# A gated depool and FFN kernel: the index work of batches 4 to 7 and the flag test moved into the main loop, the selection matrix moved to ScalarE, and a reordered prologue

## What was changed

Index work is split in two groups of four batches (n = 0, 1). Group 0 is done in the prologue; the steps of group 1 (`one_hots`, `count`, `mask_counts`, `expand`, `merge_below`) are put behind halves 3 to 6 of the loop, and the flag test behind halves 8 and 10. `merge_below` adds `rows_below` into `own_rows`, so that `spread` of batches 2 to 7 is one product and no longer two. `make_pick` is two ScalarE activations and no longer one VectorE comparison. The low part of the bias is made on GpSimd and copied by ScalarE. Six of thirteen `keep_warm` products are gone, and the prologue has another order.

```diff
@@ ScalarE
+            def make_pick(b):
+                wait(act, "plug_mm", b + 1)
+                wait(act, "pick_done", b)
+                A.activation(apart[:], plug_ps[:], ACT.Square, bias=far_by).then_inc(s["apart_done"], 1)
+                wait(act, "apart_done", b + 1)
+                wait(act, "g_done", 2 * b - 2)
+                A.activation(pick[:, b % 2].rearrange("p j t -> p (j t)"), apart[:], ACT.Relu, bias=near_by, scale=-1.0
+                             ).then_inc(s["pick_done"], 1)
...
-            root1_half(0)
             dp_high(0)
             high1(2)
-            A.mul(b2_b, b2_b, tg[:, 1:2]).then_inc(s["b2_scaled"], 1)
+            make_pick(0)
+            root1_half(0)
+            act.wait_ge(s["bias_low"], 1)
+            act.wait_ge(s["bias_hi"], 1)
+            A.copy(bias_rows[P // 2:, :], bias_lo[P // 2:, :]).then_inc(s["bias_split"], 1)
+            root1_half(1)
             high1(3)
+            scale(1)
             ctx_squares(1)
             ctx_root(1)
-            root1_half(1)
-            scale(1)
-            high1(4)
             high2(0)
             root1(1)
+            high1(4)
             scale(2)
-            root2(0)
             act.wait_ge(s["w2_ready"], 1)
             A.copy(w2_hi[:], w2_f[:]).then_inc(s["w2_hi_ready"], 1)
+            root2(0)
+            A.mul(b2_b, b2_b, tg[:, 1:2]).then_inc(s["b2_scaled"], 1)
...
                 if i % 2 == 1 and b + 1 < B:
                     dp_high(b + 1)
+                    make_pick(b + 1)
@@ VectorE
-                V.tensor_scalar(pick[:, b % 2].rearrange("p j t -> p (j t)"), plug_ps[:], 1.0, q_next[:, 0:1],
-                                ALU.max, ALU.is_equal).then_inc(s["pick_done"], 1)
...
+            def merge_below(n):
+                if n == 0:
+                    dve.wait_ge(s["plug_mm"], 2)
+                wait(dve, "expanded", n + 1)
                 V.tensor_tensor(
+                    own_rows[:, n], own_rows[:, n],
+                    rows_below[:, n].unsqueeze(1).unsqueeze(3).to_broadcast([P, TPB, HI, LO // TPB]),
+                    ALU.add).then_inc(s["merged"], 1)
...
             sums2(0)
+            residual(1)
+            recip2(0)
             sums1(4)
-            for i in range(1, H + 2):
+            sums1(5)
+            dp_low(1)
+            sums2(1)
+            recip1(2)
+            for i in range(2, H + 2):
...
+                if i == 4:
+                    mask_counts(1)
...
+                finish(i - 2, by_tile=i == H + 1)
                 if i == 5:
-                    V.tensor_copy(inrow_ps[:, LO:], inrow[:, 1]).then_inc(s["inrow_up"], 1)
-                    dve.wait_ge(s["inrow_up"], 1)
-                    own_part(1, inrow_ps[:, LO:])
+                    wait(dve, "apart_done", 4)
+                    expand(1)
+                if i == 2:
+                    merge_below(0)
+                if i == 3:
+                    one_hots(1)
+                if i == 6:
+                    merge_below(1)
@@ TensorE
             def spread(b):
                 wait(pe, "expanded", b // 4 + 1)
-                wait(pe, "pick_done", b)
+                wait(pe, "apart_done", b)
...
+                if b > 1:
+                    wait(pe, "merged", b // 4 + 1)
+                last = T.matmul(plug_ps[:], chosen, own_rows[:, b // 4].rearrange("p j h a -> p (j h a)"), start=True,
+                                stop=b > 1)
+                if b < 2:
+                    last = T.matmul(plug_ps[:].rearrange("p (j h a) -> p j h a", j=TPB, h=HI), chosen,
+                                    rows_below[:, 0].unsqueeze(1).unsqueeze(3).to_broadcast([P, TPB, HI, LO // TPB]),
+                                    start=False, stop=True)
+                last.then_inc(s["plug_mm"], 1)
```

More of the change, by code:

```diff
@@ L59, in build_gated_depool_ffn @@
         eps, eps_sq = con[:, C_EPS:C_EPS + 1], con[:, C_EPS + 1:C_EPS + 2]
+        far_by, near_by = con[:, C_NEAR:C_NEAR + 1], con[:, C_NEAR + 1:C_NEAR + 2]
         msk = sb("msk", [P, M_END], F16)
@@ L69, in build_gated_depool_ffn @@
         bias_rows = sb("bias_rows", [P, D], F32R)
+        bias_lo = sb("bias_lo", [P, D], F32R)
         idle_w = sb("idle_w", [P, 2 * D], BF16)
@@ L105, in build_gated_depool_ffn @@
         iota_hi = sb("iota_hi", [P, HI, 4], BF16)
-        hot_hi = sb("hot_hi", [P, 2 * PT, HI, 4], BF16)
-        hot_lo = sb("hot_lo", [P, 2 * PT, LO, 4], BF16)
+        hot_hi = sb("hot_hi", [P, 2, PT, HI, 4], BF16)
+        hot_lo = sb("hot_lo", [P, 2, PT, LO, 4], BF16)
         bound = sb("bound", [P, 2, 4 * LO], F16)
-        inrow = sb("inrow", [P, 2, LO], F16)
+        in_rows = sb("in_rows", [P, 2], F16)
         own_rows = sb("own_rows", [P, 2, TPB, HI, LO // TPB], F16)
@@ L142, in build_gated_depool_ffn @@
         pick = sb("pick", [P, 2, TPB, P], F32R)
+        apart = sb("apart", [P, S])
         far = in_sb[:].rearrange("p i c -> p (i c)")
@@ L174, in build_gated_depool_ffn @@
         ends_ps = g_ps[:].rearrange("p a b -> p (a b)")[:, 0:PT * B]
[L175 to L179, removed]
+        mean1_ps, corr_ps, mean2_ps = a_ps[1][:, 0, :], b_ps[0], b_ps[1][:, 0, :]
+        count_ps = (t2_ps[:].rearrange("p a b -> p (a b)")[:, 0:4 * LO], plug_ps[:, 128:128 + 4 * LO])
+        total_ps, flag_ps = plug_ps[:, 256:258], plug_ps[0:1, 288:289]
+        own_ps, inrow_ps = plug_ps[:, 0:LO], plug_ps[:, 4 * LO:5 * LO]
         out_v = out.rearrange("b (p h j) d -> b p h (j d)", p=P, h=2)
@@ L186, in build_gated_depool_ffn @@
                  "w2_gated", "w2_mean", "w2_ready", "w2_hi_ready", "w2_split", "gb_scaled", "ginit_up", "b2_scaled",
-                 "bias_hi", "bias_split", "lens_read", "ends", "idx", "hots", "counted", "bounds", "own", "inrow", "inrow_up", "inrow_kept", "expanded",
+                 "bias_hi", "bias_low", "bias_split", "lens_read", "ends", "idx", "hots", "counted", "bounds", "own", "inrow", "inrow_kept", "expanded", "merged", "flag_mm",
                  "totals", "flag_in", "flag_set",
-                 "ctx_sqd", "ctx_std", "ctx_r", "u_done", "dp_mm", "dph_done", "dpl_done", "plug_mm",
+                 "ctx_sqd", "ctx_std", "ctx_r", "u_done", "dp_mm", "dph_done", "dpl_done", "plug_mm", "apart_done",
                  "pick_done", "stats1", "std1_s", "s1_done", "xt_hi_done", "xt_lo_done", "a_done", "t_done", "tx_done",
@@ L509, in _, with one_hots @@
             dve.wait_ge(s["iotas"], 1)
[L510 to L514, removed]
+            def one_hots(n):
+                for hot, part, width in ((hot_hi, bhi, HI), (hot_lo, blo, LO)):
+                    last = V.tensor_tensor(
+                        hot[:, n],
+                        part[:].rearrange("p (c b) -> p c b", b=B)[:, :, 4 * n:4 * n + 4].unsqueeze(2).to_broadcast([P, PT, width, 4]),
+                        iota_hi[:, 0:width, :].unsqueeze(1).to_broadcast([P, PT, width, 4]), ALU.is_equal)
+                last.then_inc(s["hots"], 1)
@@ new lines, in mask_counts, with expand @@
+            def mask_counts(n):
+                dve.wait_ge(s["counted"], n + 1)
+                V.scalar_tensor_tensor(out=bound[:, n], in0=count_ps[n], scalar=1.0, in1=block_mask, op0=ALU.min,
+                                       op1=ALU.mult).then_inc(s["bounds"], 1)
+            def expand(n):
+                dve.wait_ge(s["bounds"], n + 1)
+                V.tensor_reduce(own_ps, bound[:, n].rearrange("p (b l) -> p l b", b=4), AX.X, ALU.max
+                                ).then_inc(s["own"], 1)
+                dve.wait_ge(s["own"], n + 1)
+                V.tensor_tensor_scan(inrow_ps, reset_lo[:, 0:LO], own_ps, 0.0, ALU.mult, ALU.add
+                                     ).then_inc(s["inrow"], 1)
+                dve.wait_ge(s["inrow"], n + 1)
+                V.tensor_tensor(rows_below[:, n], less, inrow_ps[:, LO - 1:LO].to_broadcast([P, HI]), ALU.mult)
+                if n == 1:
+                    V.tensor_copy(in_rows[:, n:n + 1], inrow_ps[:, LO - 1:LO]).then_inc(s["inrow_kept"], 1)
+                else:
+                    V.tensor_copy(in_rows[:, n:n + 1], inrow_ps[:, LO - 1:LO])
+                V.tensor_tensor(
+                    own_rows[:, n], same.unsqueeze(1).unsqueeze(3).to_broadcast([P, TPB, HI, LO // TPB]),
+                    inrow_ps.rearrange("p (a j) -> p j a", j=TPB).unsqueeze(2).to_broadcast([P, TPB, HI, LO // TPB]),
+                    ALU.mult).then_inc(s["expanded"], 1)
@@ L515, in _ @@
+            one_hots(0)
             dve.wait_ge(s["w1_mean"], 1)
@@ L524, in _ @@
             dve.wait_ge(s["msk_in"], 16)
[L525 to L537, removed]
-                V.tensor_tensor(
[L539 to L550, removed]
+            mask_counts(0)
+            expand(0)
+            def merge_below(n):
+                if n == 0:
+                    dve.wait_ge(s["plug_mm"], 2)
+                wait(dve, "expanded", n + 1)
+                V.tensor_tensor(
+                    own_rows[:, n], own_rows[:, n],
```

(114 more changed lines are left out.)

28 lines of the change are left out of this document (3 added, 25 removed).

## What the kernel has to compute

```python
# layer 1
h = rmsnorm(layernorm(x), g_res) @ W_in + b_in
h_patch = rmsnorm(ctx, g_init)[..., :256]
boundary_mask[b, (cumsum(patch_lens[b]) - 1)] = 1      # 1024 lengths a batch, all 4 here
depool = scan over patches of h_patch (decay a, per batch)
plug = clip(cumsum(boundary_mask) - 1, 0, plen - 1)
x = x + tanh(g_xattn) * (depool[batch, plug] + h)
# layer 2
y = layernorm(x)
x = x + tanh(g_ffn) * (y @ W.T + b + (y @ V_r) @ C.T)
```

## Baseline

| | value |
|---|---|
| median of 3 runs | 89.71 us (89.48 to 89.97) |
| the profiled execution | 90.14 us, its span 88.0 us |
| TensorE (PE) busy | 78.9 us, 90% of the span |
| VectorE (DVE) busy | 76.8 us, 87% |
| GpSimd (POOL) busy | 63.8 us, 73% |
| ScalarE (ACT) busy | 51.6 us, 59% |
| mean granted clock of TensorE | 0.993 |

### One profiled run, no edit

The page is one execution under the profiler, slowest core; times in us unless marked ns, Lnnn a source line. Parts: engine busy times, 40 slices in busy tenths (PEclk is TensorE's granted clock), DMA queues, the critical chain, the costliest instruction groups (busy, mean ns, idle before and its releaser), DMA issues.

```text
span 88.0 us, 1866 instructions
## 1 busy us (share of the span) xinstructions
PE 78.9 (90%) x602; PEld 70.1 (80%) x602; DVE 76.8 (87%) x180; ACT 51.6 (59%) x132; POOL 63.8 (73%) x61
## 2 busy tenths in 40 slices
PE   4993899999699999999989999999999999998900
PEld 1262768678599999899969998999899989897800
DVE  1279899999989999999999999899989796999820
ACT  0699919865996739673946396649753343333000
POOL 6302954699999998999698969988999672855000
PEclk9999999999999999999999999999999999999997
DMA  1999999999998960392303030303030320023351
GB/s 13 304 379 388 390 408 406 400 408 404 408 389 327 332 261 11 35 345 97 119 0 119 11 119 0 119 0 119 18 113 0 119 90 29 36 90 119 123 183 62
DMA packets 6827, 16.05 MB, mean 182 GB/s; under 512 B 896, under 2 KB 1408, under 8 KB 6816
## 3 DMA queue, kind: packets, MB, share of 16 engines
q1 hardware_dynamic: 6384, 15.44, 46.7%
q10 hardware_dynamic: 432, 0.47, 2.1%
HBM read 11.71 MB, written 4.19 MB: 181 GB/s over the span
## 4 chain that ended last, share of the span: by engine, by line
PE 54%; DVE 24%; ACT 7%; issue 6%; DMA 4%; DVEq 0%; ACTq 0%
PE a_ps L750 17%; PE b_ps L803 17%; PE t_ps L778 7%; PE g_ps L790 6%; DVE x_sb L433 5%; DVE bn L411 4%; DMA first_sb<-in_first 4%; DVE out_sb L457 3%; PE dp_ps L813 3%; PE plug_ps L825 2%; DVE pick L480 1%; PE plug_ps L826 1%; ACT L336 1%; DVE dp_lo L472 1%; DVE x1t_lo L437 1%
## 5 line engine op out<-in xcount | busy, mean ns | idle before, releaser
L690 POOL TENSOR_TENSOR xt_lo<-in_sb,xt_hi 128x512 fp32r<-128x512 f32 x16 | 20.6, 1292 | 10.7 <-ACT xt_hi L305 5.6
L685 POOL TENSOR_TENSOR out_sb<-x_sb,second_sb 128x512 f32<-128x512 f32 x16 | 20.7, 1291 | 4.3 <-DVE x_sb L433 4.3
L695 POOL TENSOR_TENSOR t_sb<-t_sb,in_sb 128x512 f32<-128x512 f32 x15 | 19.4, 1292 | 0.7 <-ACT t_sb L314 0.7
L328 ACT CAST x1t_hi<-t_ps 128x512 fp32r<-128x512 f32 x16 | 9.4, 588 | 17.9 <-PE t_ps L778 17.9
L750 PE MATMUL a_ps<-w_hi,xt_hi 128*128 128x256 f32 x60 | 18.6, 310 | 0.0
L803 PE MATMUL b_ps<-w_hi,x1t_hi 128*128 128x256 f32 x62 | 17.4, 281 | 0.0
L803 PE MATMUL b_ps<-w_lo,x1t_hi 128*128 128x256 f32 x62 | 17.2, 277 | 0.0
L803 PE MATMUL b_ps<-w_hi,x1t_lo 128*128 128x256 f32 x62 | 17.2, 277 | 0.0
L750 PE MATMUL a_ps<-w_hi,xt_lo 128*128 128x256 f32 x60 | 16.8, 280 | 0.0
L750 PE MATMUL a_ps<-w_lo,xt_hi 128*128 128x256 f32 x60 | 16.7, 279 | 0.0
L314 ACT ACTIVATE t_sb<-a_ps,s 128x256 f32<-128x256 f32 x30 | 12.5, 467 | 3.3 <-PE a_ps L750 2.0
(11 more groups left out here) (119 smaller groups left out, 160.7 us busy)
## 6 DMA issues: line engine op xcount, KB each, us to landing
in_sb<-in_x SPq DMA_DIRECT2D x16, 512.0 KB, 9.1
out_x<-out_sb SPq DMA_DIRECT2D x15, 256.0 KB, 2.1
ctx_sb<-in_ctx SPq DMA_DIRECT2D x8, 256.0 KB, 7.5
second_sb<-in_second SPq DMA_DIRECT2D x1, 384.0 KB, 6.3
first_sb<-in_first ACTq DMA_DIRECT2D x1, 258.0 KB, 3.1
gb_sb<-in_gain_bias SPq DMA_DIRECT2D x1, 256.0 KB, 5.3
out_x<-out_sb SPq DMA_DIRECT2D x2, 128.0 KB, 2.9
con<-in_consts ACTq DMA_DIRECT2D x1, 131.0 KB, 4.8
```

Of the source, the lines that this page charges most:

```text
L328: A.copy(x1t_hi[:, i % 2], t2_ps[:]).then_inc(s["hi2"], 1)
L685: G.tensor_tensor(out_sb[:, i], x1_sb[:, i % 3], b2_b.unsqueeze(1).to_broadcast([P, 2, D]), ALU.add).then_inc(s["x1b_done"], 1)
L690: G.tensor_tensor(xt_lo[:, i % XR], xt_sb[:, i], xt_hi[:, i % XR].bitcast(F32), ALU.subtract).then_inc(s["xt_lo_done"], 1)
L695: G.tensor_tensor(t_sb[:, i % TR], t_sb[:, i % TR], x_sb[:, i], ALU.add).then_inc(s["tx_done"], 1)
```

## Forecast, written ahead of the run

VectorE was taken to bound the kernel up to about 27 us, then TensorE: 89.7 + 2.1 - 0.4 - 0.55 = 90.85 us, put at 90.4 as reordering may save a little; range 88.3 to 91.8.

## Timing with the edit

Run time went up by 11.1%.

| | before | after |
|---|---|---|
| median | 89.59 us (4 runs, 89.48 to 89.97) | 99.72 us (4 runs, 99.38 to 100.87) |
| ratio to before, 95% interval | | 1.111 [1.105, 1.117] |
| profiled execution, its span | 90.14 us, 88.0 us | 99.38 us, 97.5 us |
| mean granted clock | 0.993 | 0.928 |

The account below looks back on a forecast made before the run.

Parts of the forecast that it names:

- the sum's loss of 2.1 us up to half 7: Loop on TensorE: new waits make transposes 3, 4, 6 and 7 later by 0.9, 1.5, 1.4 and 2.1 us.
- Merge of the batches' rows: VectorE behind finish(0): merge of some 0.35 us, half of hot_lo, holds spread(2); the second merge stops spread(4) likewise.
- Beside GpSimd: Halves 3 to 6: group 1's one-hots (1.0 us) and expansion (1.4, of which 0.68 was there before) hold VectorE back.
- Picks on ScalarE: Ahead of transpose 1's high part: bias scaling (0.4) and pick (1.15) put residual(2) at 26.9 against 26.37, 0.5 us lost.
- Residual(1) 2.5 us earlier: Prologue loses one comparison, the bias subtraction and half its index work: residual(1) some 2.5 us earlier, little of it surviving.
- The way to 88.6 us: ScalarE keeps up, VectorE runs gapless to residual(2), 2 us earlier than in the sum; chance of over 0.5% faster 0.29.
- What was to come back: After half 7, TensorE bounds: two more spreads give back 0.4 us and the shorter tail 0.55 us.

## Looking back

### Why the prediction was wrong

The direction was right, slower, and the size was not: 90.4 us forecast with a range to 91.8, 99.7 measured. The step that failed is the sum's loss of 2.1 us up to half 7: residual(7), the sum that closes layer 1 of that half, began 10.2 us later (58.47 against 48.26). The main cause is that the change makes TensorE wait, for merges on VectorE and for picks on ScalarE, and that its clock falls to half behind the gaps. With four parts of the change undone together (two products and no merge, the pick on VectorE, nine idle products around the first count, and the one-hots of batches 4 to 7 in the prologue) the kernel took 91.9 us against 89.9: 7.9 of the 10.1 us came back.

How the loss divides is read from single traces. Of the 10.46 us by which residual(15) began later, the prologue from the first attend to residual(0) holds 3.42, residual(0) to (2), with the second pick, 1.42, the two stretches that wait for a merge 2.94 + 1.21 = 4.15, and residual(3) to (6), with the one-hots and the expansion, 1.14. Half clock has some 2.7 us of the prologue's part and 1.4 of the first merge's. With the merges alone taken out the kernel took 94.6 us and not 99.7 (the fastest executions 93.3 and 99.4), but the traced execution of it had kept its clock in the prologue too, so these 5.1 us are not the merges' alone.

- Clock. The forecast had no term for it, and this step missed most, about 4.1 us in the trace. The sum has nothing for the six idle products that go, and took TensorE's gaps for free time. The granted clock stood at 0.50 (1.2 of 2.4 GHz) from 8.5 to 18.7 us: with no merges and a clock that stayed up, the stretch from the first attend to residual(0) took 6.93 us, with the half clock 9.65, so 2.7 us. Behind the first merge it was at 0.50 again, 35.8 to 39.2 us: that stretch took 7.57 us, and 6.18 in a run that kept its clock and had the pick on VectorE, so about 1.4 us. Over whole executions the link is looser. Taking the six idle products out of the kernel before and changing nothing else cost 1.3 us, but two of its four executions kept a clock of 0.993 and 1.000 and took 91.3 and 91.2 us, no less than the 90.6 and 91.1 us of the two at 0.961 and 0.971; and the changed kernel took 100.0 us at 0.979 and 99.4 at 0.928. The Trainium skill, TensorE: Matmul & The Clock Gate, Part 1, says that the throttled state is the default and that activity releases it. The traces agree: it fell behind waits of TensorE, and rose again after a run of work.
- Merge of the batches' rows. I priced it at 0.35 us, half of a one-hot comparison of 1024 columns (0.69 us); the product that makes `own_rows`, 512 columns of 16 bits at 0.68 us, was the nearer row. The merge took 0.68 us when GpSimd was idle at its start and 1.37 beside a busy one, and TensorE waited 1.96 us for it, where the sum had the transpose of half 3 late by 0.9 in all; residual(3) began 7.9 us later. The mechanism (the merge stands behind `finish(0)`, the last scaling of half 0, and TensorE is there first) was right, its size was not. Of the price without contention: the Trainium skill, VectorE: DVE Perf Modes, "Mode 2×_1P — pack two bf16 into one 32-bit read", asks for 16-bit operands with steps of one; the merge's second operand has a step of zero inside, and the trace shows 0.68 us for 512 columns against 0.69 for the 1024 of the one-hots.
- Beside GpSimd. I took durations of the prologue for operations in the loop. Those with two SBUF inputs are held there: the one-hots alone, put into the loop of the kernel before, took 2.3 us there for 1.0 us of work (91.3 us against 89.9, ratio 1.017 [1.010, 1.023]), and in a kernel with merges, picks and clock mended one took 4.38 us and that kernel 97.2 us (its fastest execution, of which there is no trace, 93.5); with the one-hots moved to the prologue it took 91.9 us. Each held operation ended 0.3 to 0.6 us behind one of GpSimd's. The Trainium skill, GPSIMD Engine Reference, Specifications, says that GpSimd shares its SBUF interfaces with VectorE and contends with VectorE instructions that have two SBUF inputs. The traces agree. The kernel before shows it in one place, where I had not looked: 256 columns with two SBUF inputs took 1.00 us beside GpSimd and ended 0.28 us behind its operation, and 256 with one input from PSUM took 0.40. How long the first takes with GpSimd idle, no run shows.

The kernel before, these two operations of VectorE, and GpSimd beside the first:

```profile
11.39 1.00 DVE L549 TENSOR_TENSOR bias_rows<-gb_sb,bias_rows 64x256 fp32r<-64x256 f32 x1
...
13.77 0.40 DVE L472 TENSOR_TENSOR dp_lo<-dp_ps,dp_hi 128x256 fp32r<-128x256 f32 x1
```

```profile
10.84 1.27 POOL L690 TENSOR_TENSOR xt_lo<-in_sb,xt_hi 128x512 fp32r<-128x512 f32 x1
```

- Picks on ScalarE. Right in kind: they stand ahead of the high part of transpose 1. I had residual(2) at 26.9 us, 0.5 us late; in the changed kernel it was at 31.29, at full clock at 28.84 with the picks on ScalarE and 26.47 with the pick on VectorE. The root ahead of them was to come 0.5 us earlier than 21.17 us and came at 24.88, at full clock at 22.44. They take 1.35 us and not 1.15, and the first of them stands ahead of the root that residual(0) needs, which the sum left out: 0.67 us up to residual(0), 1.33 from residual(0) to (2), about 2.0 us.
- Residual(1) 2.5 us earlier. In the changed kernel it was 1.9 us later (24.95 against 23.02). With the pick on VectorE and full clock it was 1.5 us earlier (21.47 against 23.02), and that was gone by residual(2): residual(0) to (2) took 10.66 us against 10.58 before, with the statistics of halves 4 and 5 now among VectorE's work there. The way to 88.6 us that I named was therefore closed even with ScalarE out of the way.
- What was to come back. One product less for each of two more batches and a shorter tail were to give 0.95 us after half 7. From residual(7) to residual(13) the changed kernel takes 25.32 us against 25.10, and from residual(15) to the last operation of VectorE 5.17 against 5.14. In the changed order one product against two does save 0.35 us over that stretch (25.32 against 25.67 with the pick on VectorE in both), but with two products this stretch still takes 0.57 us more than in the kernel before. Twelve products of `ffn`, and those of `attend`, follow each other at 117 to 118 ns and not 114, at a granted clock of 1.00 in both. Over the 144 of them in these six halves that makes 0.5 us (an estimate), nearly all of it; why they are slower, no run here shows.

What stays open: the executions of kernels with one-hots in the loop of the new order lay up to 7 us apart (93.73 to 100.57 us with the pick on VectorE). A held one-hot would do that, but only one execution of each has a trace, so for the others it is argued and not shown.

### What to carry to other kernels

Before moving an operation into a loop, ask what the other engines do there: a VectorE operation that reads two SBUF tensors is sure to cost no more than its own time only when GpSimd is idle; read one operand from PSUM (as the kernel before did for `own_rows`), or place it where GpSimd waits. Work that is taken from a prologue's TensorE, idle products too, may cost the clock in the gap that it leaves: here the stretch behind it took 9.65 and not 6.93 us. When several repairs are tried, run them together too: undone alone, the merges gave 5.1 us and the picks 3.1 by the medians, both together 1.5; by the fastest execution of each it was 6.1, 5.7 and 5.7. They did not add up by either count. In the profiled execution with both undone the mended chain had brought the one-hots next to a busy GpSimd.

### What the runs showed of the hardware

- A VectorE comparison of 128x1024 16-bit elements with two SBUF inputs took 0.68 or 0.69 us in the prologues of all eleven traces and 0.68, 0.68, 0.79, 0.83, 1.01, 4.25 and 4.38 us in loops. In the two longest it outlasted three GpSimd operations of 1.25 to 1.30 us that followed each other without a gap, and ended about 0.55 us behind the last; in others it, or the merge, came in between two of them and stretched the next (1.72 and 1.75 us for 1.29). What decides between the two no run here shows.
- With the same work up to residual(0) the clock fell in the prologue in one profile and not in the other: the stretch from the first attend took 9.65 and 6.93 us with the picks on ScalarE, and 8.39 and 6.26 us with the pick on VectorE.
- The four products that make the mean of the first weights, near 5 us, took 1.06 to 1.20 us in seven of the eleven traces and 2.00 to 2.04 us in the other four, with the clock given as 1.00 in all. In this early stretch the durations tell more than the clock of the row.
